# A top-2 expert layer inside a macaron block: a token's two expert rows stored by slot, the lower ones loaded and added ahead of the last scatter

### What is the reference?

```python
x = x + 0.5 * ffn(layernorm(x))      # layer 0
x = x + mamba(layernorm(x))
x = x + 0.5 * ffn(layernorm(x))      # layer 1, same expert weights
# ffn: 8 experts, the 2 best per token
topw, sel = top_k(softmax(x @ gate_w.T), 2);  topw /= topw.sum(-1)
hact = up * gelu(gate)               # width 512, gate and up by x @ W_e
out  = sum over the token's 2 experts of topw * (hact @ down_e)
```

### What was edited?

The DRAM array is ordered (partition, k, column): k = 0 holds, for each token, the row of its lower slot, k = 1 that of its higher slot. A lower slot is always of an earlier expert, so it lies in a tile before the last expert's first. DVE counts these tiles per ring place (`count_lo_tiles`); SP reads the six counts, waits for so many scatters, and loads all lower rows (1 MB) with one transfer. The higher rows (1 MB) are loaded in the old pieces after the last scatter. DVE adds both with one fused instruction per column; ACT scales nothing. The two weights are put in slot order (`row_w`). `second_weights` and ACT's exponential move ahead of the tiles, most of `setup` into DVE's step for tile 36 in layer 0.

```diff
-    ybuf: three buffers in ring_space and one in gate, (c k d)
+    lo_rows = ring_space[:, 0:GROUPS * GT] as (c d); hi_rows: two in ring_space, two in gate
# SP
-    y_rows = y_dram[l].rearrange("(p c k) d -> p c k d", k=TOPK, p=P)
+    y_rows = y_dram[l].rearrange("(p k c) d -> p k c d", k=TOPK, p=P)
+    sp.wait_ge(lo_known, l + 1)
+    counts = [sp.value_load(lo_count[0:1, r:r + 1], ...) for r in range(RING)]
+    for r in range(RING):
+        sp.wait_ge(scattered[r], counts[r])
+    sp.sem_inc(lo_landed, 1)
+    sp.wait_ge(lo_landed, l + 1)
+    sp.dma_start(lo_rows, y_rows[:, 0]).then_inc(lo_loaded, 16)
     for r in range(RING):
         sp.wait_ge(scattered[r], 16 * (l + 1) * PER_SLOT[r])
     for i, (g, a, b) in enumerate(PIECES[l]):
-        sp.dma_start(ybuf[g][:, a:b], y_rows[:, g * GC + a:g * GC + b]).then_inc(y_loaded[l][i], 16)
+        sp.dma_start(hi_rows[g][:, a:b], y_rows[:, 1, g * GC + a:g * GC + b]).then_inc(y_loaded[l][i], 16)
# ACT
-    scale_experts(0, i), scale_experts(1, i) for every piece
+    nc.scalar.preload_act_table_set("natural_log_exp_and_others")   # at its start
     row_ids(0)
+    second_weight(0)
     ffn(0)
-    second_weight(0)
# DVE, route
-    chain(dve.tensor_reduce(slot_i[:].rearrange("p (k c) -> p k c", k=TOPK), prod[:], AX.X, ALU.add))
+    chain(dve.tensor_reduce(slot_of[:], prod[:], AX.X, ALU.add))
+    dve.tensor_tensor(slot_i[:, 0:C], slot_of[:, 0], slot_of[:, 1], ALU.min)
+    chain(dve.tensor_tensor(slot_i[:, C:J], slot_of[:, 0], slot_of[:, 1], ALU.max))
...
-    dve.tensor_scalar(get_i[:], put_i[:], 1, T - 1, ALU.logical_shift_right, ALU.bitwise_and).then_inc(index_ready, 1)
+    dve.tensor_scalar(get_p[:], put_i[:], 1, T - C, ALU.logical_shift_right, ALU.bitwise_and)
+    chain(dve.tensor_scalar(get_c[:], put_i[:], C - 1, None, ALU.bitwise_and))
+    dve.tensor_tensor(get_i[:], get_p[:], get_c[:], ALU.add).then_inc(index_ready, 1)
# DVE, ffn(l), ahead of the tile steps
+    count_lo_tiles(l)
+    second_weights(l)      # now with 7 more small instructions for row_w
# DVE, new
+    def count_lo_tiles(l):
+        chain(dve.tensor_scalar(below[:, 0:NT], consts[:, K_TILE:K_TILE + NT], base[:, E - 1:E], None, ALU.is_lt))
+        chain(dve.tensor_reduce(lo_tiles[:], below[:].rearrange("p (m r) -> p r m", r=RING), AX.X, ALU.add))
+        for r in range(RING):
+            i = dve.tensor_scalar(lo_count[:, r:r + 1], lo_tiles[:, r:r + 1], 16.0, 16.0 * l * PER_SLOT[r], ...)
+        i.then_inc(lo_known, 1)
+    def add_lo(l):
+        dve.wait_ge(half_w_ready, l + 1)
+        dve.wait_ge(lo_loaded, 16 * (l + 1))
+        for c in range(C):
+            m = dve.scalar_tensor_tensor(out=x[:, c, :], in0=lo_rows[:, c, :], scalar=row_w[:, 0, c:c + 1],
+                                         in1=x[:, c, :], op0=ALU.mult, op1=ALU.add)
+        m.then_inc(lo_added, 1)
     # add_hi(l, i): as add_second, of hi_rows and row_w[:, 1], after lo_added, and it reports x_moved
-    add_first(l, i): dve.tensor_tensor(rows, rows, ybuf[g][:, a:b, 0, :], ALU.add).then_inc(x_moved, 1)
# DVE, layer 0 after the tiles
-    second_weights(0); sel_r copy; setup()
-    add_experts(0, 0); add_experts(0, 1); moved_statistics(1); add_second(0, 2); normalise(1, 0); add_first(0, 2) ...
+    add_lo(0); output_constant()      # out_c; the rest of setup is in the step of tile 36
+    add_hi(0, 0); add_hi(0, 1); moved_statistics(1); add_hi(0, 2); normalise(1, 0) ...
# DVE, layer 1 after the tiles
+    add_lo(1)
     for i in range(len(PIECES[1])):
-        add_experts(1, i)
+        add_hi(1, i)
```

More of the change, by code:

```diff
@@ L211, in macaron_block @@
         half_w = sb("half_w", [P, TOPK, C])
+        in_order = sb("in_order", [P, 3, C])
+        straight = sb("straight", [P, TOPK, C])
+        crossed = sb("crossed", [P, TOPK, C])
+        row_w = sb("row_w", [P, TOPK, C])
+        below = sb("below", [P, RING * max(PER_SLOT)])
+        lo_tiles = sb("lo_tiles", [P, RING])
+        lo_count = sb("lo_count", [P, RING], I32)
+        get_p = sb("get_p", [P, NT], I32)
+        get_c = sb("get_c", [P, NT], I32)
         ntile = sb("ntile", [P, E], I16)
@@ L215, in macaron_block @@
         slot = sb("slot", [P, C, E])
+        slot_of = sb("slot_of", [P, TOPK, C], I16)
         slot_i = sb("slot_i", [P, J], I16)
@@ L247, in macaron_block @@
         gate = sb("gate", [P, T])
-        ybuf = [rows.rearrange("p (c k d) -> p c k d", k=TOPK, c=GC) for rows in
-                [ring_space[:, i * TOPK * GT:(i + 1) * TOPK * GT] for i in range(3)] + [gate[:, 0:TOPK * GT]]]
+        lo_rows = ring_space[:, 0:GROUPS * GT].rearrange("p (c d) -> p c d", d=D)
+        hi_rows = [rows.rearrange("p (c d) -> p c d", d=D) for rows in
+                   [ring_space[:, (GROUPS + i) * GT:(GROUPS + i + 1) * GT] for i in range(2)]
+                   + [gate[:, (2 + i) * GT:(3 + i) * GT] for i in range(2)]]
         delta = xn[:].rearrange("p c d -> p (c d)")
@@ L370, in _ @@
                     sp.dma_start(vectors[:], vectors_in).then_inc(vectors_in_s, 16)
+                sp.wait_ge(lo_known, l + 1)
+                counts = [sp.value_load(lo_count[0:1, r:r + 1], min_val=16 * (l * PER_SLOT[r] + 1),
+                                        max_val=16 * (l + 1) * PER_SLOT[r]) for r in range(RING)]
+                for r in range(RING):
[3 more added lines that the diff above has]
+                sp.dma_start(lo_rows, y_rows[:, 0]).then_inc(lo_loaded, 16)
                 for r in range(RING):
@@ L393, in _ @@
             pool.memset(neg_one[:], -1.0)
+            pool.memset(below[:], 0.0)
             pool.memset(eps[:], EPS)
@@ L546, in scale_output @@
                 i.then_inc(out_scaled_s, 1)
[L548 to L556, removed]
             def load_table(function, i):
@@ L672, in mamba @@
                 nc.scalar.copy(out_gate[:], ps[:, SETUP_BANK[1], 0:2 * E]).then_inc(router_copied, 1)
-                for i in range(4):
-                    scale_experts(0, i)
                 load_table(ACT.Silu, 0)
                 copy_turned(1, 0)
-                scale_experts(0, 4)
                 copy_turned(1, 1)
@@ L756, in _ @@
             ffn(1)
-            for i in range(len(PIECES[1])):
-                scale_experts(1, i)
         @block.tensor
@@ L1194, in second_weights @@
                 dve.wait_ge(e2_ready, l + 1)
+                for i, relation in enumerate((ALU.is_lt, ALU.is_gt, ALU.is_lt)):
+                    dve.tensor_tensor(in_order[:, i], slot_of[:, 0], slot_of[:, 1], relation)
                 chain(dve.tensor_scalar(den[:], e2[:], 1.0, None, ALU.add))
@@ L1250, in step @@
                         up_weights(i + TURN_AHEAD, slot + TURN_AHEAD)
+                    if l == 0 and isinstance(i, int) and i == NT - TAIL:
+                        setup()
                 dve.wait_ge(experts_ready, l + 1)
@@ L1265, in add_second @@
                     at = g * GC + c
-                    m = dve.scalar_tensor_tensor(out=x[:, at, :], in0=ybuf[g][:, c, 1, :], scalar=half_w[:, 1, at:at + 1],
+                    m = dve.scalar_tensor_tensor(out=x[:, at, :], in0=hi_rows[g][:, c, :], scalar=row_w[:, 1, at:at + 1],
                                                  in1=x[:, at, :], op0=ALU.mult, op1=ALU.add)
[L1268 to L1282, removed]
+                m.then_inc(x_moved, 1)
             def moved_statistics(i):
```

36 lines of the change are left out of this document (20 added, 16 removed).

### What did one profiled run look like?

How to read it: one execution, slowest core, us unless ns; L and a number is a source line. 1 busy time by engine, 2 the same in 40 slices (tenths; PEclk the granted TensorE clock), 3 DMA queues, 4 the chain that set the end, 5 groups by cost and what they waited for, 6 DMA issues and landing times. The chain is left out here.

```text
span 454.3 us, 9998 instructions
## 1 busy us (share of the span) xinstructions
PE 399.7 (88%) x2636; PEld 313.9 (69%) x2637; DVE 306.3 (67%) x761; ACT 239.6 (53%) x575; POOL 277.3 (61%) x262
## 2 busy tenths in 40 slices
PE   8689999999996798989979889992899999999940
PEld 5359999999996343334434345681599999999940
DVE  5735555555554876999999989999455555555516
ACT  3645444444443657696776856535554444444404
POOL 2157777777533132678687787766477767776330
PEclk9959999999997799999999989987799999999985
DMA  7943111112102300000000000001111111112016
GB/s 245 379 173 88 48 52 47 42 44 44 37 22 52 136 0 0 1 1 1 1 0 0 0 1 0 1 1 47 66 52 48 49 43 47 48 43 38 22 47 238
DMA packets 11964, 25.03 MB, mean 55 GB/s; under 512 B 3485, under 2 KB 4260, under 8 KB 11936
## 3 DMA queue, kind: packets, MB, share of 16 engines
q1 hardware_dynamic: 6944, 15.38, 9.7%
q0 software_dynamic: 4992, 9.32, 7.5%
HBM read 17.34 MB, written 8.26 MB: 56 GB/s over the span
## 5 line engine op out<-in xcount | busy, mean ns | idle before, releaser
L840 PE MATMUL ps<-xT,w_now 128*128 128x128 f32 x1248 | 154.2, 277 | 0.8 <-ACT xT L578 0.7
L840 PEld LDWEIGHTS ps<-xT,w_now 128*128 128x128 f32 x1248 | 147.4, 194 | 1.5 <-ACT xT L578 1.2
L1233 DVE TENSOR_TENSOR hidden<-ps,hidden 128x256 f32<-128x256 f32 x156 | 59.0, 420 | 93.5 <-PE ps L840 93.5
L595 ACT ACTIVATE hidden<-ps 128x256 f32<-128x256 f32 x156 | 51.4, 381 | 110.5 <-PE ps L840 110.4
L438 POOL DMA_INDIRECT expert_rows<-ysb,put_i x78 | 79.1, 1014 | 46.9 <-DVE ysb L1241 28.6
L430 POOL DMA_INDIRECT xg<-xn_rows,get_i x78 | 80.8, 1036 | 43.5 <-issue 21.1
L490 POOL TENSOR_TENSOR shared<-ring_space,shared 128x512 f32<-128x512 f32 x64 | 82.0, 1288 | 33.8 <-DVE ring_space L1351 28.9
L865 PE MATMUL ps<-w_down,hidden 128*128 x624 | 81.9, 275 | 0.0
L975 PE MATMUL ps<-shared,consts 128*128 128x512 f32 x128 | 69.9, 629 | 7.8 <-POOL shared L490 7.5
L865 PEld LDWEIGHTS ps<-w_down,hidden 128*128 128x128 f32 x624 | 75.7, 192 | 0.0
L709 ACT COPY shared<-ps 128x512 f32<-128x512 f32 x64 | 37.5, 587 | 33.8 <-DVE ring_space L1351 18.6
(11 more groups left out here) (163 smaller groups left out, 407.9 us busy)
## 6 DMA issues: line engine op xcount, KB each, us to landing
w_gate_up<-in_experts SPq DMA_DIRECT2D x8, 512.0 KB, 9.1
xn_rows<-xn SPq DMA_DIRECT2D x8, 256.0 KB, 4.1
w_down<-in_experts SPq DMA_DIRECT2D x1, 2048.0 KB, 10.4
ring_space<-expert_rows SPq DMA_DIRECT2D x4, 512.0 KB, 5.8
xg<-xn_rows,get_i POOLq DMA_INDIRECT x78, 2.7
expert_rows<-ysb,put_i POOLq DMA_INDIRECT x78, 2.3
x<-in_x_rows SPq DMA_DIRECT2D x4, 256.0 KB, 4.5
ring_space<-expert_rows SPq DMA_DIRECT2D x4, 256.0 KB, 3.5
```

What stands on the lines that cost most here:

```text
L595: nc.scalar.activation(gelu[:, slot % 2, half], ps[:, GATE_BANK[slot % 2], half], ACT.Gelu).then_inc(gelu_done, 1)
L840: m = pe.matmul(ps[:, bank, f * P:(f + 1) * P], w_now[:, slot % W_SLOTS, first + f * P:first + (f + 1) * P], xT[:, slot % X_SLOTS, :], sta ...
L1233: dve.tensor_tensor(hact[:, slot % H_SLOTS, half], ps[:, UP_BANK[slot % 2], half], gelu[:, slot % 2, half], ALU.mult).then_inc(hact_done, 1)
```

### How long did it take before?

| | us |
|---|---|
| median of 3 runs (453.77 to 456.93) | 454.63 |
| the profiled execution | 456.06 |
| its span in the trace | 454.3 |
| PE busy | 399.7 (88%) |
| DVE busy | 306.3 (67%) |
| POOL busy | 277.3 (61%) |
| ACT busy | 239.6 (53%) |

### Did it help?

Change in run time: -1.4%.

| | us |
|---|---|
| the changed kernel, median of 4 runs (447.19 to 451.88) | 448.57 |
| the kernel before, 4 runs beside it (453.77 to 456.93) | 455.17 |
| ratio, with its 95% interval | 0.9858 (0.9816 to 0.99) |
| profiled execution after / before | 448.69 / 456.06 |
| its span after / before | 446.9 / 454.3 |

The change is 1.4% faster. The forecast was 448.7. The profiled execution fell by 7.4, where the sum had 5.95, so the steps have to be read one by one.

A forecast was written before the change was run, and what follows sets the result against it. PE, busy 88% of the span, bounds the kernel; the change works where the chain leaves PE. Routing +0.85, middle -2.4, end -4.4 sum to -5.95: 450.1 us for the profiled execution, 448.7 for a median, range 446.6 to 452.1.

The forecast's parts named there:

- the sum: Whole kernel: routing +0.85, middle -2.4 and end -4.4 give -5.95 us, from 456.06 to 450.1 for the profiled execution.
- Early load: Both layers: lower rows loaded during the last tiles cost nothing on the path, if the cover holds; layer 1's scatters done at 423.9.
- End: Layer 1 after the last tile: sixteen early adds fill DVE's gap of 6.29 and 1 MB loads in place of 2; -4.4 us.
- Middle: Layer 0 after the last tile: first turn 1.5 us sooner, and PE's wait of 0.88 at the last turn gone; -2.4 us.
- Routing: DVE's routing: min/max and index pairs add 0.28 us each, +0.57 in layer 0 and +0.28 in layer 1; +0.85 us.
- Moved work: Small instructions moved ahead of the tiles and setup moved into tile 36's step: no cost, covered by DVE's idle time.
- Rival A: Behind the tiles in both layers: new adds hold up POOL's last scatters; slower, 457.5 us, or 449.3 by the skill's rule; chance 6%.
- the sign that I read ahead of the change: Before the change, a DVE instruction on 128 x 16 beside a scatter took 0.38 us, read as DVE and POOL interfering.
- Rival B: Both layers: the early load waits for all scatters; +2.3 at the end, +6.1 in the middle, +9.3 us in all, 463.9; chance 3%.
- Rival C: Layer 0's middle gives nothing, as PE's small matmuls behind the later `out_c`, or its clock, hold its path; 451.1 us; chance 15%.
- The signs of being wrong: Last scatter landing later after the last copy, DVE waiting for higher rows beyond the first two pieces, or a changed tiles' period.
- the sum's lower bound: Whole kernel: all bounds together gave -7.8 to -2.6 us; the lower bound is -7.8, or 446.8 for a median.

The follow-up runs named there:

- the second undone kernel: The changed kernel with layer 0's loads and adds behind the tiles as before, setup still early and layer 1 as changed: 450.86 us, ratio 0.99 to the kernel before.
- the undone kernels: The changed kernel with one place put back as before: layer 1's end (453.10 us, ratio 0.9932), or layer 0's loads and adds behind the tiles (450.86 us, 0.99).
- the kernel with late adds: The changed kernel with lower rows still loaded early, but added only when each piece of higher rows has landed: 454.22 us, ratio 0.9973 to the kernel before.

### Why was the prediction right?

**Early load: as said.** It was issued at 420.54 in layer 1 and 124.38 in layer 0, 12 and 15 ahead of the last copy, and nothing waited for it. The forecast had it 12.4 ahead in layer 1 (436.34 - 423.9).

**End: -4.4 predicted, -3.9 measured.** From load to last add it is -4.39 in the two profiles compared, which looks exact and is partly luck (with the second profile of each, 4.4 to 5.3). An add is 4.28 / 16 = 0.27, not 0.285; the first 128 KB was there after 2.41, not 2.6 (2.12 when the change was run again). The Trainium skill, DMA: Bandwidth & Descriptors, Anatomy of one DMA, fits transfers issued from GpSimd, while these go out from SP; the estimate of 2.3 worked out from it was still nearer than mine. Against that DVE waited for the third piece, 0.53, which I had taken to be in. What the sum lacked lies outside that stretch: the final store took 2.77 in place of 2.36, the last scatter 2.21 in place of 2.09.

**Middle: -2.4 predicted, -2.9 measured.** The first turn came 1.79 sooner (I had 1.5), as `out_c` was made 0.5 sooner than worked out (shorter adds, a shorter hand-over), and the clock-keeping matmuls took 5.06 in place of 4.52. Behind it 1.10 in place of 0.88 went with the lost `add_first`. Each link that I named is in the rows: PE's stretch starts as its small matmuls end, and the wait at the last turn is gone. But that PE's chain ends last there was a close thing: in the kernel with layer 1's end undone, with the same middle and a higher clock in the small matmuls, DVE's did.

**Routing: +0.85 predicted, +0.8 measured for the steps.** Pair by pair from the rows, 0.27 and 0.31 in layer 0, 0.2 in layer 1. But the profile of the whole did not show it as a loss: the earlier rise of the clock at the head gives 1.25 back in most profiles. This is the step that the prediction missed. It counted the routing's delay and did not ask what a later start of PE's clock-keeping matmuls would do to the clock.

**Moved work: nothing, as said.** The first tile's product in layer 1 still comes after an idle stretch of DVE (1.61), and setup in tile 36's step was done as tile 37's product began (133.96).

**Rival A** has a trace, but not its size. The last scatter's instruction took 1.07 to 1.08 wherever lower adds ran beside it, and 0.98 where no adds did in layer 1; it started 1.38 after the last copy's start in both kernels. The scatter before it, which starts 0.1 ahead of the first add, stayed at 0.98. The Trainium skill, SBUF — State Buffer, Who interferes with whom, has an instruction like these adds contend with GpSimd instructions that read SBUF, and from that I had worked out an estimate of 0.3 a place. The runs show 0.1, in the instruction's length and not in its start. Of the sign that I read ahead of the change, a DVE instruction of 0.38 beside a scatter, "twice its neighbours" was too much: the two nearest took 0.25 and 0.30. **Rival B** was priced at 463.9 and measured, when made true, at 463.86; that it agrees so well is luck, since the parts miss both ways, by up to 2. **Rival C** fell with the second undone kernel.

**The signs of being wrong.** Two of the three that the prediction named came, both small: the last scatter landed 0.12 later after the last copy (1.38 + 2.21, before 1.38 + 2.09), and DVE waited for a third piece of higher rows (0.53). The third did not: layer 1's tiles take 112.84 from first gather to last copy, before 112.95. And the sum's lower bound holds a slip: with three pairs at 0.25 it is -7.55, not -7.8.

So the forecast of the median, 448.7 against 448.57, is right for its two large terms, which the undone kernels bear out (5.0 and 2.8 over the change by the medians, 3.9 and 2.4 by the ratios). That it is right to 0.1 is luck: the misses above go both ways, and the median fell by 6.6 from 455.17, where the forecast has 5.95 from 454.63.

### What carries over to other kernels?

When results go out through memory and come back, ask which of them are final early, and do their arithmetic early too: the early load without the early adds gained 0.6 to 1.1 at the end, with them 4.4 to 5.3. Follow the path behind the edit to the last store, and ask of every added delay what the waiting engine's clock does. Making an input ready sooner gains nothing where PE then idles ahead of the next group (2.94, and a convolution of 5.40 for 3.71).

### What did the hardware show that was not expected?

- About 0.3 more of PE idle ahead of the head's clock-keeping matmuls (0.82 to 1.12) went with an earlier rise of the clock: the first eight matmuls 1.16 in place of 2.07, some 1.25 for the layer, and a granted 0.69 to 0.99 over that stretch in place of 0.50, in nine of ten profiles with the added steps.
- An idle stretch of PE of 2.94 was followed by a granted 0.67 and a convolution of 5.40 in place of 3.71, though fifteen matmuls at full clock stood ahead of it. In the kernel with late adds an idle stretch of 1.03 at the same place went with the same 5.40, while 0.24 to 0.41 in four other profiles left it at 3.70 to 3.71.
- Back-to-back DVE adds of 128 x 128 from two places in SBUF made a POOL scatter instruction that started beside them 0.1 longer (0.98 to 1.07), and it was no later to start.
- The final store, from the last add to the end of the span, took 2.76 to 2.88 in six profiles where SP's row of stores spans 4.0 to 5.6, and 2.1 to 2.4 in six where it spans 8.1 to 9.0. That the stores get in each other's way when they go out closer together would fit; it was not tried apart.
